# Two tiles entering first and later preparations in the first slots, and global attention's weighted sums one tile later

### What does this kernel compute?

```python
def _L0_attn_ref(x, Wq, Wk, Wv):
    q, k, v = x @ Wq, x @ Wk, x @ Wv              # per sequence, 1024 x 128
    logits = jnp.einsum('bnd,bmd->bnm', q, k)     # 1024 x 1024
    score = jax.nn.softmax(logits, axis=-1) * NORM_FACT
    return jnp.einsum('bnm,bmv->bnv', score, v)

def _L0_ffn_ref(x, ...):
    for i in range(6):
        x = attn_layer(shift_tokens(x), Wqkv[i], q_scale[i], k_scale[i], Wo[i]) + x
        x = ffn_layer(shift_tokens(x), ln_g[i], ln_b[i], W1[i], b1[i], W2[i], b2[i]) + x
    return x

x = L0_attn_x
x = x + 0.5 * _L0_ffn_ref(_layernorm(x), ...)
x = x + _L0_attn_ref(_layernorm(x), Wq, Wk, Wv)
x = x + 0.5 * _L0_ffn_ref(_layernorm(x), ...)
return x
```

### What does the change do?

At the start, VectorE enters only tiles 0 and 1 ahead of the slots, and two more in each of slots -3 to 3; the casts of identity and masks move to slot 5, and TensorE waits for them at its first scores. GpSimd prepares only groups 0 and 1 and the tables of position 0 ahead of the slots; groups 2 and 3 are split in slots -1 and 0, and the tables of positions 1 to 7 in slots 1 to 7. SyncE starts the load of group 3 behind the shifts of tiles 0 and 1, where it stood ahead of all shifts.

In the global attention, TensorE does the weighted sum of tile i-1 behind the transposes of tile i; ScalarE does the exponentials of tile i+1 ahead of its copy for tile i; VectorE takes the maximum of tile i+1 ahead of the sums and the copy of tile i, and finishes tile i-1 behind that copy.

```diff
 # SyncE
-            for g in range(2, GROUPS):
-                sp.wait_ge(wq_ready, g - 1)
-                load_wq(0, g)
+            sp.wait_ge(wq_ready, 1)
+            load_wq(0, 2)
...
                 for T in range(TILES):
                     sp.wait_ge(x_ent, h * TILES + T + 1)
                     shift(shift_a, T)
+                    if h == 0 and T == 1:
+                        sp.wait_ge(wq_ready, 2)
+                        load_wq(0, 3)
 # GpSimd, in slot(h, m)
+                if h == 0 and m in (-1, 0):
+                    wq_split(0, m + 3, False)
+                    wq_split(0, m + 3, True)
+                if h == 0 and 1 <= m < TPS:
+                    tables(0, m)
 # GpSimd, ahead of the slots
-            for g in range(GROUPS):
+            for g in range(2):
                 wq_split(0, g, False)
                 wq_split(0, g, True)
-                if g == 0:
-                    pool.wait_ge(const_in, 16 * 2)
-                for tq in (2 * g, 2 * g + 1):
-                    tables(0, tq)
+            pool.wait_ge(const_in, 16 * 2)
+            tables(0, 0)
 # TensorE, in slot(h, m), at the scores
                     pe.wait_ge(qkT_ready, N(s) + 2)
+                    if h == 0 and s == 0:
+                        pe.wait_ge(mask_ready, 2)
 # TensorE, global attention
+                    def weighted(i):
+                        pe.wait_ge(g_ptc, q * (2 * TPS) + 2 * i + 2)
+                        if i:
+                            pe.wait_ge(g_out, G + i)
+                        for k in range(TPS):
+                            t = mm(OUTP[:, 0:P], GPT[:, i % 2, k * P:(k + 1) * P], GV[:, k, :], start=(k == 0), stop=(k == TPS - 1))
+                        t.then_inc(g_av, 1)
+
                     scores(0)
                     for i in range(TPS):
...
                         for k in range(TPS):
                             t = tr([TPS_, PTB][k // 4][:, (k % 4) * P:(k % 4 + 1) * P], GP[:, i % 2, k * P:(k + 1) * P], IDF[:, :])
                         t.then_inc(g_pt, 1)
-                        pe.wait_ge(g_ptc, q * (2 * TPS) + 2 * i + 2)
                         if i:
-                            pe.wait_ge(g_out, G + i)
-                        for k in range(TPS):
-                            t = mm(OUTP[:, 0:P], GPT[:, i % 2, k * P:(k + 1) * P], GV[:, k, :], start=(k == 0), stop=(k == TPS - 1))
-                        t.then_inc(g_av, 1)
+                            weighted(i - 1)
+                    weighted(TPS - 1)
                     pe.wait_ge(g_out, G + TPS)

-            pe.wait_ge(mask_ready, 2)
 # ScalarE, global attention
-                    for i in range(TPS):
+                    def exponentials(i):
...
+                    exponentials(0)
+                    for i in range(TPS):
+                        if i + 1 < TPS:
+                            exponentials(i + 1)
                         act.wait_ge(g_pt, G + i + 1)
 # VectorE, in slot(h, m), between the copies of QT/KT and the sums of squares
+                if h == 0 and m in (-3, -2, -1, 0, 1, 2, 3):
+                    enter(range(2 * m + 8, 2 * m + 10))
+                if h == 0 and m == 5:
+                    dve.wait_ge(id_in, 16)
+                    dve.tensor_copy(IDB[:, :], IDF[:, :]).then_inc(mask_ready, 1)
+                    dve.wait_ge(mask_in, 16)
+                    dve.tensor_copy(MASK[:, :, :], MRAW).then_inc(mask_ready, 1)
 # VectorE, global attention
                     row_max(0)
                     for i in range(TPS):
+                        if i + 1 < TPS:
+                            row_max(i + 1)
                         dve.wait_ge(g_exp, G + i + 1)
...
                         dve.tensor_copy(GPT[:, i % 2, 512:1024], PTB[:, :]).then_inc(g_ptc, 1)
-                        if i + 1 < TPS:
-                            row_max(i + 1)
-                        finish(i)
+                        if i:
+                            finish(i - 1)
+                    finish(TPS - 1)
 # VectorE, ahead of the slots
             outer_statistics(1)
-            enter()
-            dve.wait_ge(id_in, 16)
-            dve.tensor_copy(IDB[:, :], IDF[:, :]).then_inc(mask_ready, 1)
-            dve.wait_ge(mask_in, 16)
-            dve.tensor_copy(MASK[:, :, :], MRAW).then_inc(mask_ready, 1)
+            enter(range(2))
```

More of the change, by code:

```diff
@@ L873, in outer_statistics, with enter @@
                 dve.wait_ge(ent_newton, 3 * k)
-            def enter():
-                for t in range(TILES):
+            def enter(tiles):
+                for t in tiles:
                     dve.tensor_scalar(X[:, t, :], XO[:, t, :], MV[:, t, 0:1], RSTD[:, t:t + 1], ALU.subtract, ALU.mult).then_inc(x_ent, 1)
@@ L1088, in _ @@
                     outer_statistics(3)
-                    enter()
+                    enter(range(TILES))
                 for m in range(FIRST, END):
```

### What does the profiler show before the change?

The page is one execution under the profiler, slowest core; times in us unless marked ns, Lnnn a source line. Parts: engine busy times, 40 slices in busy tenths (PEclk is TensorE's granted clock), DMA queues, the critical chain, the costliest instruction groups (busy, mean ns, idle before and its releaser), DMA issues.

```text
span 3540.6 us, 175222 instructions
## 1 busy us (share of the span) xinstructions
PE 3341.7 (94%) x72227; PEld 2618.5 (74%) x72227; DVE 2879.5 (81%) x8445; ACT 2769.6 (78%) x10046; POOL 2369.9 (67%) x3082
## 2 busy tenths in 40 slices
PE   5999999999999999999668999999999999999997
PEld 4777777777777777777446777777777777777775
DVE  6887888887888888887457887888888888888885
ACT  3887887887888788788226887887888888888885
POOL 6786786786686677675006876776776776776672
PEclk8999999999999999999899999999999999999999
DMA  3001000100100100100001001001001001000000
GB/s 89 17 8 33 20 12 21 31 11 21 30 14 21 29 14 20 32 14 9 4 3 39 14 15 30 17 18 30 17 17 30 18 17 30 17 15 14 11 10 18
DMA packets 167543, 73.27 MB, mean 21 GB/s; under 512 B 117720, under 2 KB 164320, under 8 KB 166752
## 3 DMA queue, kind: packets, MB, share of 16 engines
q1 hardware_dynamic: 166752, 62.07, 7.1%
HBM read 35.81 MB, written 1.05 MB: 10 GB/s over the span
## 4 chain that ended last, share of the span: by engine, by line
PE 68%; ACT 17%; POOL 6%; issue 5%; DVE 3%; DMA 0%; SPq 0%; POOLq 0%; DVEq 0%; ACTq 0%
PE b_v L643 14%; PE b_out L619 8%; ACT PR L751 7%; PE b_s L578 7%; PE b_t L554 7%; PE b_qk L509 5%; PE b_qk L510 3%; PE b_qk L511 3%; PE b_pt L538 3%; PE b_pt L543 3%; PE b_s L659 3%; POOL QKR L436 3%; PE b_s L600 2%; ACT GS L806 2%; PE b_t L564 2%
## 5 line engine op out<-in xcount | busy, mean ns | idle before, releaser
L751 ACT ACTIVATE PR<-b_s,BIAS,RN 128x64 f32<-128x64 f32 x3072 | 1210.3, 423 | 37.3 <-DVE BIAS L894 35.3
L436 POOL TENSOR_TENSOR QKR<-QKC,QKS 128x512 f32<-128x512 f32 x768 | 986.0, 1284 | 14.7 <-DVE QKS L917 14.0
L643 PE MATMUL b_v<-WVO,XTF 128*32 128x128 f32 x24576 | 837.1, 275 | 5.9 <-issue 4.2
L735 ACT ACTIVATE VR<-b_v 128x512 f32<-128x512 f32 x724 | 448.4, 619 | 466.2 <-PE b_v L643 466.1
L643 PEld LDWEIGHTS b_v<-WVO,XTF 128*32 128x32 f32 x24576 | 665.8, 110 | 46.8 <-issue 6.4
L751 ACT ACTIVATION_READ_ACCUMULATOR PR<-b_s,BIAS,RN 128x1 f32 x3072 | 692.3, 225 | 0.0
L430 POOL TENSOR_TENSOR PR<-PR,RSUM 128x256 f32<-128x256 f32 x768 | 471.9, 614 | 317.2 <-DVE RSUM L968 316.9
L915 DVE TENSOR_TENSOR QKC<-b_qk,TABC 128x512 f32<-128x512 f32 x768 | 526.6, 686 | 70.1 <-POOL QKR L436 42.4
L447 POOL TENSOR_TENSOR XTL<-XTF,XTH 128x128 fp32r<-128x128 f32 x192 | 87.9, 458 | 685.3 <-ACT XTH L787 600.6
L760 ACT ACTIVATE SQ<-b_qk 128x512 f32<-128x512 f32 x768 | 482.8, 629 | 53.5 <-PE b_qk L511 53.2
L955 DVE TENSOR_REDUCE SS<-SQ 128x8 f32<-128x512 f32 x768 | 519.1, 676 | 0.0
(11 more groups left out here) (142 smaller groups left out, 5963.5 us busy)
## 6 DMA issues: line engine op xcount, KB each, us to landing
WQR<-wqkv SPq DMA_DIRECT2D x48, 256.0 KB, 3.2
XSA<-X SPq DMA_DIRECT2D x384, 32.0 KB
XSA<-X SPq DMA_DIRECT2D x384, 31.8 KB
WVT<-wvt SPq DMA_DIRECT2D x12, 512.0 KB, 4.5
WO<-wo SPq DMA_DIRECT2D x12, 512.0 KB, 5.7
XSA<-X SPq DMA_DIRECT2D x336, 0.2 KB
W<-w SPq DMA_DIRECT2D x12, 341.0 KB, 3.3
W<-w SPq DMA_DIRECT2D x12, 128.0 KB
```

The lines of the kernel that those rows point to most:

```text
L436: pool.tensor_tensor(QKR[:, n % QKR_RING, :], QKC[:, n % 2, :], QKS[:, n % 2, :], ALU.add).then_inc(rot_added, 1)
L643: last = mm(VPS[i * WIN:(i + 1) * WIN, w * P:(w + 1) * P], XTF[:, T % XTF_RING, w * WIN:(w + 1) * WIN], WVO[:, i, g, :], start=True, stop= ...
L751: e = A(PR[:, s % 4, :, i, :], S2[:, s % 2, i * KEYS:(i + 1) * KEYS].rearrange("p (a b) -> p a b", a=2), ACT.Exp, bias=BIAS[:, s % 2, i:i ...
```

### What were the times without the change?

| what | value |
|---|---|
| time, median of 3 runs | 3548.05 us (3544.98 to 3554.92) |
| the profiled execution | 3542.43 us, span 3540.6 us |
| PE busy | 3341.7 us (94%) |
| DVE / ACT / POOL busy | 2879.5 (81%) / 2769.6 (78%) / 2369.9 us (67%) |
| chain that ended last | PE 68%, ACT 17%, POOL 6%, issue 5%, DVE 3% |

### What happened to the run time?

About level: a run takes 0.39% less time than it did.

The kernel after the change takes 3539.25 us (median of 7 runs, 3533.98 to 3543.93); the kernel before took 3553.05 us in the runs beside it (median, 3544.98 to 3559.6). The ratio is 0.9961, 95% interval 0.9947 to 0.9975: about 14 us less, between 9 and 19.

What follows compares the result with a forecast made beforehand. Both changed stretches were taken to lie wholly on the path, with TensorE alone bounding a global-attention tile afterwards. 13 us there plus 4.5 us at the start make 17.5 us, 3548 to about 3530.5 us, range 3523 to 3540.

Steps and rivals of the forecast that it cites:

- 13 us from the global attention: Global attention: 6.5 us saved in each of two sequences of eight tiles, 13 us for both.
- 4.5 us from the start: Start: first projection about 8 us earlier, some 4 us of that given back, net about 4.5 us.
- loop over all engines: Global attention before: transposes, VectorE's copy, next maximum, exponentials, transposes again make up a tile of 5.43 us.
- The saving per tile: Global attention: TensorE's 0.78 us idle before each weighted sum goes, a tile falls from 5.43 to about 4.65 us.
- the two ends of a sequence: Global attention: first tile gains a little more, last weighted sum gives some back; 6 us counted as 6.5 a sequence.
- The first projection: Start: comes about 8 us earlier, from an earlier first shift and TensorE's 5.34 us wait shrinking to about 2.
- The first shift could go at 14.1 us, once two tiles are entered.: Start: first shift, issued at 19.4 us behind the weight loads, can go at about 14.1 us with two tiles entered.
- Some 4 us are given back: Slots 1 to 3 take six entries at 0.44 us each; casts and seven table pairs also fall in limited slots.
- A lead in the first slots is a lead at the end: Between the two changed stretches: 768 slots keep their work, so the start's net 4.5 us counts in full.

### Why was the prediction right on the whole and wrong about the start?

Forecast was 3530.5 us, about 17.5 us less than before: 13 us from the global attention and 4.5 us from the start. Measured were 3539.25 us against 3553.05, about 14 us less, ratio 0.9961 (0.9947 to 0.9975); the time lies at the upper end of the forecast range of 3523 to 3540 us. **The main cause of the saving is the new order in the global attention: with it alone, the start left as it was, the kernel took 3534.99 us against 3549.01, 14 us less, and the stretch of the global attention fell from 130.0 to 115.8 us. The new start alone changed nothing that can be measured (3549.57 us, ratio 0.9999, interval 0.9986 to 1.0012).**

**The global attention, forecast 13 us, measured 14.** The mechanism was right. Before, TensorE stopped ahead of each weighted sum until VectorE had copied the transposed exponentials; with the sum of the tile before in that place it does not stop in the middle tiles, and such a tile takes 4.38 us where it took 5.43. Both halves of the order are needed, as the prediction's loop over all engines implies:
- With only the weighted sum moved, a tile took 4.93 us: then the loop of transposes, copy, maximum and exponentials binds, and TensorE waits 0.34 us for the exponentials. The whole stretch, with the clock low for longer, took 131.2 us in that one profile and so shows no saving.
- With only maxima and exponentials early, a tile took 7.50 us: the copies stand behind them, and TensorE's wait ahead of the weighted sum grew from 0.78 to 2.86 us.

**One term was undersized and another left small.** The saving per tile was forecast as 0.78 us, the idle time that the row of the weighted sum shows, and was 1.05 us. The rest was hidden in the modelled ends of the transposes: before, their second half started at 1748.12 us and the weighted sum at 1749.51, 1.39 us later; after, 1758.49 and 1758.93, 0.44 us later. That is 0.95 us from start to start, and the step from weighted sum to scores shrank by another 0.09 (1.88 to 1.79). The page "Perfetto Trace Analysis" of the Trainium skill calls TensorE's busy time, in the note at its head, a bad metric for how close a kernel is to its limit, because matmuls are pipelined. These rows show the same care is due with the idle time beside it: 0.78 us of idle against 0.95 from start to start. The other term, the two ends of a sequence, was left small, and both its parts were larger. From the first tile's copy to the eighth's a sequence gained 8.7 us (37.5 to 28.8), the first and the last of these seven steps over 2 us each. Behind it the passage to the next sequence lost 1.6 us (24.2 to 25.8, with the clock low for 6.8 us in both) and the end of the second 1.5 us (3.2 to 4.7), since two weighted sums now stand behind the last transposes and the second waits 0.54 us for `finish`. That the sum came within 1 us of the forecast is in part luck: these sizes balance.

**The start, forecast 4.5 us, measured none.** The first projection did come 7.2 us earlier (29.26 to 22.04; forecast 8; 5.7 to 9.9 over the profiles with the old and the new start). Three steps behind it failed:
1. *The first shift could go at 14.1 us, once two tiles are entered.* It went at 16.05. The wait was not on the entries: SyncE's queue was held for 5.19 us by the issue of the load ahead of it, which still stands in its program ahead of the shifts. Before, two such loads held it for 8.40 us.
2. *Some 4 us are given back: six entries in slots 1 to 3, at 0.44 us each, and the casts and tables.* The eight entries ahead of them were put at nothing. VectorE stood idle for 6.60 us until the first tile was transposed, and only behind that did its program let it enter eight more tiles. The two at 13.61 us took 0.60 us together, 0.26 us from start to start; the seven from 21.29 us on, beside GpSimd's splits, took 5.88 us, 0.84 us each. VectorE's first rotary product (the projection of slot 0 times the rotary table) gained 4.5 us in place of 7.2, and the entries and casts in slots 1 to 5 took the rest: slot 8's product started at 49.55 us against 49.11. With the rest of the new start kept and VectorE's entries and casts put back ahead of the slots, GpSimd idle beside most of the entries, 16 of them took 4.48 us, the casts 0.8 us, and slot 8's product started at 44.52.
3. *A lead in the first slots is a lead at the end.* The prediction put at nothing what lies between. Even those 4.6 us did not reach the end: with VectorE's entries and casts put back the kernel took 3550.2 us, ratio 1.000, interval 0.9989 to 1.001. In its profile TensorE ran at a granted clock of 0.50, the lower of its levels of 1.2 and 2.4 GHz, from 46.5 to 70.4 us, and the slots from 8 to 16 took 39.7 us. Over all seven profiles, old start and new, these slots took 31.9 us with 1.8 us at the lower clock up to the 39.7 with 23.9, near a straight line of 0.32 us for each; the kernel before took 36.2 with 14.1. The lower clock thus accounts for the lost lead in the profile.

What stays open is whether the new start itself brings the lower clock. In slots 8 to 16 the three profiles with a new start had it for 6.8, 17.1 and 23.9 us, the four with the old one for 1.8, 6.8, 7.1 and 14.1: they overlap. Over 10 runs with VectorE's entries and casts put back the mean granted clock was 0.9808, over 23 runs of the kernel before 0.9828. Among those 23 runs, 0.001 of clock went with 1.96 us of time (straight line through them), so 0.0020 x 1.96 / 0.001 = 3.9 us, about the lost lead. But single runs of one kernel scatter by 0.0017 to 0.0029 (standard deviation). The means point to it; they do not show it.

### What carries over to other kernels?

Where an in-order engine waits for a copy of what it has just made, put its work of the tile before into that place, and move ahead, on the other engines, what the next tile needs; the moved sum alone gave 0.50 us a tile, the early maxima and exponentials alone cost 2.07, both together gave 1.05. Work taken off the way to a first result should go into the idle time ahead of it, not behind it: the same entries cost 0.28 us each there and 0.84 behind, though no gain in the kernel's time was measured from it here. Size a wait that is to be filled from start to start in the timeline, and look for a lead again some slots later before it is counted.

### What did the runs show of the hardware?

- VectorE's scaling of a tile from SBUF to SBUF (128 x 128, fp32) went at 0.26 us from start to start with GpSimd idle and at 0.84 us beside GpSimd's back-to-back products. With the new start but VectorE's entries and casts ahead of the slots, GpSimd worked without a gap from 20.66 to 44.56 us. A tiny VectorE scaling of 128 x 32 took 0.42 us at 32.44 in that time and 2.95 us at 41.66; its end fell together with the end of GpSimd's work. The page "SBUF — State Buffer" of the Trainium skill says, in the section "SBUF: two separate sides", that VectorE and GpSimd take a shared port pair as "an exclusive lock, not a bandwidth split"; these durations agree. The 2.95 us is longer than any one GpSimd product there (0.61 to 1.27 us), so as far as these rows tell, VectorE was passed over more than once; that is read from durations and no run tests it.
- One load's issue held SyncE's queue for 5.19 us, and all that its program has behind it (4.28 to 5.19 us in the three profiles with the new start; two such issues 8.39 to 10.09 us in the four with the old one).
- The lower clock cost the slots from 8 to 16 about a third of the time spent at it: over seven profiles these slots took 32.1 us and 0.32 us for each us at a granted clock of 0.50 (straight line, correlation 0.98). The same program for these slots had that clock for 1.8 to 14.1 us there in the four profiles with the old start. A difference of a few us between two profiled runs of this kernel is thus no measure of a change.
